# Mixture of experts: the gates' products behind the first gated unit's six products

**Trace summary.** The page is one execution under the profiler, slowest core; times in us unless marked ns, Lnnn a source line. Parts: engine busy times, 40 slices in busy tenths (PEclk is TensorE's granted clock), DMA queues, the critical chain, the costliest instruction groups (busy, mean ns, idle before and its releaser), DMA issues. The chain is left out here.

```text
span 444.1 us, 8796 instructions; the slowest of 8 cores (438.2 to 444.1 us)
## 1 busy us (share of the span) xinstructions
PE 407.4 (92%) x3260; PEld 290.9 (65%) x3260; DVE 309.9 (70%) x712; ACT 261.3 (59%) x488; POOL 134.5 (30%) x192
## 2 busy tenths in 40 slices
PE   8999899999999999957999997999979998879995
PEld 8546455544555544326788877798757997648984
DVE  5467688999999995014755765677989556998444
ACT  3465677777786877934535442445557753489432
POOL 4539903213054220307000002000856101973010
PEclk9999999999999999985999998799969999999999
DMA  4313523022151510308650000000000000000000
GB/s 106 103 40 72 104 22 77 11 67 61 18 125 37 118 49 3 81 1 222 177 174 1 1 1 1 1 0 3 1 0 1 0 2 2 0 1 1 2 1 24
DMA packets 19164, 19.02 MB, mean 43 GB/s; under 512 B 11159, under 2 KB 16328, under 8 KB 19122
## 3 DMA queue, kind: packets, MB, share of 16 engines
q1 hardware_dynamic: 15362, 12.02, 10.4%
q0 software_dynamic: 3712, 6.41, 7.0%
q10 hardware_dynamic: 48, 0.03, 0.0%
HBM read 11.84 MB, written 0.79 MB: 28 GB/s over the span
## 5 line engine op out<-in xcount | busy, mean ns | idle before, releaser
L921 DVE TENSOR_REDUCE a1m_maxima<-a1m_side 128x1 f32<-128x512 f32 (+1 forms) x208 | 126.3, 666 | 18.3 <-PE a1m_side L687 17.8
L863 ACT ACTIVATE a1m_probs<-a1m_score 128x1024 f32<-128x1024 f32 (+1 forms) x104 | 105.6, 1024 | 28.2 <-PE a1m_score L750 27.9
L687 PE MATMUL a1m_side<-a_k,a_q 64*128 64x512 f32 (+1 forms) x256 | 74.3, 407 | 0.4 <-DMA a_k<-a_k_lo 0.3
L750 PE MATMUL a1m_score<-a_q,a_k 64*128 64x256 f32 (+1 forms) x416 | 73.2, 308 | 0.3 <-DVE a_k_lo L471 0.3
L781 PE MATMUL a1m_o<-a1m_probs,a_v 128*9 128x256 f32 (+1 forms) x832 | 64.4, 381 | 4.3 <-ACT a1m_probs L863 2.1
L687 PEld LDWEIGHTS a1m_side<-a_k,a_q 64*128 64x128 f32 x256 | 38.7, 184 | 41.5 <-issue 20.2
L750 PEld LDWEIGHTS a1m_score<-a_q,a_k 64*128 64x128 f32 (+1 forms) x416 | 46.6, 181 | 7.7 <-issue 6.9
L341 POOL DMA_DIRECT2D a_k<-a_k_hi x28 | 14.2, 514 | 70.5 <-ACT a1m_shift_rows L836 52.3
L2042 ACT ACTIVATE arena<-e_score,e_bias_s,e_inverse_s 128x128 f32<-128x128 f32 (+1 forms) x64 | 30.1, 489 | 6.7 <-DVE e_bias_s L2184 6.5
L1757 POOL TENSOR_TENSOR e_inverse_s<-e_norms_s,t_minus_half 128x8 f32<-128x8 f32 x16 | 26.6, 1667 | 14.6 <-DVE e_norms_s L2160 14.0
L1752 POOL TENSOR_TENSOR e_rstd_s<-e_var_s,t_minus_half 128x2 f32<-128x2 f32 x8 | 5.6, 701 | 79.7 <-DVE e_var_s L2074 79.6
(11 more groups left out here) (318 smaller groups left out, 865.6 us busy)
## 6 DMA issues: line engine op xcount, KB each, us to landing
arena<-in_L_ffn_W_dram POOLq DMA_DIRECT2D x16, 128.0 KB, 3.6
m_wqkv<-in_L_ffn_wqkv_dram SPq DMA_DIRECT2D x2, 768.0 KB
a_k<-a_k_hi SPq DMA_DIRECT2D x28, 50.0 KB
a_k<-a_k_hi POOLq DMA_DIRECT2D x28, 50.0 KB, 2.5
a_k<-a_k_lo POOLq DMA_DIRECT2D x28, 50.0 KB, 3.5
a_k<-a_k_lo SPq DMA_DIRECT2D x28, 50.0 KB
m_w<-in_L_ffn_W_dram SPq DMA_DIRECT2D x1, 1364.0 KB, 7.7
a_ctx<-in_ctx_dram SPq DMA_DIRECT2D x2, 576.0 KB
```

Source lines behind the costliest of these rows:

```text
L687: mm = pe.matmul(side[bank][:, j * width:(j + 1) * width], q4[b][rows, h0 // 2 + p, qt * P:(qt + 1) * P], k4[n % SLOTS][rows, p, at:at + w ...
L750: return pe.matmul(score_ps[step % 2][0:n, cols], k4[g % SLOTS][rows, p, t * P:t * P + n], q4[b][rows, h0 // 2 + p, :], start=True, stop=True)
L863: act.activation(probs[step % NPB][0:n, :], score_ps[step % 2][0:n, :], ACT.Exp, scale=float(HD1) ** -0.5).then_inc(probs_done, 1)
L921: dve.tensor_reduce(to, from_, X, ALU.max).then_inc(max_done, 1)
```

**Timings so far.**

| | before |
|---|---|
| median of 3 runs | 446.39 us (445.71 to 448.06) |
| profiled execution | 445.93 us, span of its slowest core (core 3) 444.1 us |
| spans of the cores 0 to 7 | 438.2, 438.2, 442.8, 444.1, 442.8, 443.7, 443.1, 441.5 us |
| mean granted TensorE clock of the cores 0 to 7 | 0.981, 0.980, 0.965, 0.962, 0.965, 0.962, 0.961, 0.969 |
| TensorE busy, core 3 | 407.4 us (92%) |
| VectorE, ScalarE busy, core 3 | 309.9 us (70%), 261.3 us (59%) |

**Computes.**

```python
gate_logits = jnp.einsum('bsd,ed->bse', x, Wg)
top_v, top_i = jax.lax.top_k(gate_logits, TOP_K)          # TOP_K = 2 of 8 experts
mask = jnp.any(top_i[..., :, None] == jnp.arange(NUM_EXPERTS), axis=-2)
gating = jax.nn.softmax(jnp.where(mask, gate_logits, -jnp.inf), axis=-1)
h1 = jnp.einsum('bsd,ehd->bseh', x, W1)                   # HIDDEN = 341
h2 = jnp.einsum('bsd,ehd->bseh', x, W2)
hidden = jax.nn.silu(h1) * h2
expert_out = jnp.einsum('bseh,edh->bsed', hidden, W3)
return jnp.einsum('bsed,bse->bsd', expert_out, gating)
```

**Change tried.** The gates' products leave the `tensor` program of `gates`, and with them the waits for the gates' weights, for the free bank, and for the turned x. They are now a function of their own, which `mixture` calls behind the six products of unit 0 and ahead of the turning of the next weights. Nothing is changed on the other engines.

```diff
-        def tensor(pe):
-            pe.wait_ge(k.wg_in, 16)
-            pe.wait_ge(*self.emptied(2))
-            pe.wait_ge(*normed)
-            for t in range(NT):
-                mm = pe.matmul(self.logit_ps[:, t * NE:(t + 1) * NE], k.xnT[:, t * P:(t + 1) * P], k.wgT[:], start=True, stop=True)
-            mm.then_inc(self.logits_done, 1)
...
-        return {"gpsimd": gpsimd, "tensor": tensor, "scalar": scalar, "vector": vector, "meanwhile": meanwhile}
+        return {"gpsimd": gpsimd, "scalar": scalar, "vector": vector, "meanwhile": meanwhile}
+
+    def form_logits(self, pe):
+
+        k = self.k
+        pe.wait_ge(k.wg_in, 16)
+        pe.wait_ge(*self.emptied(2))
+        for t in range(NT):
+            mm = pe.matmul(self.logit_ps[:, t * NE:(t + 1) * NE], k.xnT[:, t * P:(t + 1) * P], k.wgT[:], start=True, stop=True)
+        mm.then_inc(self.logits_done, 1)
...
             for e, c, u in units:
                 hidden(e, c, u)
+                if u == 0:
+                    self.form_logits(pe)
                 if self.FIRST_JOBS + u < len(self.jobs):
                     self.turn(pe, self.FIRST_JOBS + u)
```

**Estimate beforehand.** TensorE was taken to bound the kernel where the change acts, nearly without idle time until about 270 us. The 0.80 us lost on its queue was priced at 0.6: 446.4 + 0.6 = 447.0 us, range 445.1 to 448.9.

**Effect.** New time over old: 1.0042, so close to no change.

| | before | after |
|---|---|---|
| median of 22 executions each | 446.48 us (445.12 to 460.35) | 448.98 us (444.89 to 480.76) |
| ratio after to before, 95% interval | | 1.0042 (1.0026 to 1.0059) |
| profiled execution | 445.93 us | 444.89 us |
| spans of the cores 0 to 7 | 438.2 to 444.1 us | 443.1, 441.2, 442.3, 442.5, 442.8, 441.7, 441.3, 442.7 us |
| TensorE busy, slowest core | 407.4 us (92%) | 405.4 us (91%) |

The change makes the kernel slower by 0.42%, about 1.9 us. The ratio leaves disturbed executions out; the median of the 20 others after the change is 448.66 us. The profiled execution after is the fastest of its 22, so its end tells nothing of the ratio. What it does show is the stretch where the change acts.

What follows compares the result with a forecast made beforehand.

Steps and rivals of the forecast that it cites:

- the price of a delayed clock: Experts' stage: light products behind heavy ones delay the clock's rise; 446.4 + 0.8 + 1.4 = 448.6 us or a little more.
- the old order hid the making of x's two parts under the gates' products: Ahead of the first unit: ScalarE and VectorE make x's parts by 206.46 and 207.18, during the gates' 1.70 us on TensorE.
- VectorE's choice of experts stayed off the path: After the gates' products: VectorE's first choice of experts, at 211.28 before, stays off TensorE's path.
- this loss costs only half at half clock: TensorE's queue at the first unit: 0.80 us lost at half clock costs only 0.40 at full clock.
- the likeliest case for the clock: First unit: the clock rises at the same moment, costing 0.40 us, or moves with the work, costing 0.80; 0.6 taken.
- strongest way to slower: Experts' stage: light products behind heavy ones delay the clock's rise by 1.4 us of full-clock work; slower by over 0.5%: 0.12.
- the slowest of eight cores averages out much of the falls at the change of stages: Change of stages (275 to 280 us): a shift under 1 us may move the half-clock fall either way, largely averaged out.

Runs made afterwards that it cites:

- the second set of the changed kernel: The changed kernel run once more, unaltered, for a second trace on the same chip as the other follow-ups: ratio 1.0039 to before, 448.87 us median of 12.

**Why the prediction was right in its range and wrong on the clock.**

The prediction gave 447.0 us, within 0.5% of before, with a range from 445.1 to 448.9. Measured was a ratio of 1.0042: 1.9 us slower instead of 0.6. The move stayed within 0.5%, and 446.4 times the ratio is 448.3, inside the range; the median of all executions, 448.98, lies just above it. The forecast itself was three times too small. The measured time lies in the range only because the range reached past 448.6 us, the price of a delayed clock, which the forecast did not build on.

The main cause of the measured outcome: with the gates' light products (8 columns each) between the wide products (512 columns) of the first gated unit, unit 0, and the next ones, TensorE's clock rose to full 3.2 us later in the stage, 7.8 to 9.2 us after unit 0's first product on all eight cores instead of 3.0 to 4.9. The experts' stage, from the turning of x to the last mixing, became 1.78 us longer, most of it by this. With the same light products added to the kernel before, at that place and with no new idle time, the rise was late on six of eight cores (7.6 to 9.2 us) and that kernel was slower by 1.27%. With wide products of the same 1.7 us at that place it stayed at 3.9 to 5.3 us, and that kernel was slower by 0.27% only. With the gates' products put behind unit 2 it stayed at 3.1 to 5.6 us, and the experts' stage was 1.37 us shorter than after the change. For the whole time the proof is weaker: this last variant was still 0.29% slower than before (1.3 us; 95% interval 0.01% to 0.57%). By the middle values only 0.6 of the 1.9 us went away with the late rise, and the two intervals overlap, so how much of the whole it makes is not shown.

Step by step:

- That the old order hid the making of x's two parts under the gates' products was right. The second product was forecast 0.90 us earlier and came 0.99 earlier; the turning of the next weights was forecast 0.80 us later and came 0.74 later; VectorE's choice of experts stayed off the path, at 7.21 us after the turning of x before and after.
- That this loss costs only half at half clock is in keeping with the size of the stage, not tested alone: 3.16 us more at half clock are 1.58 us of full-clock work, and the 0.74 us lost on the queue at half clock 0.37, together 1.95, against 1.78 measured for the stage.
- The step that failed is the likeliest case for the clock, that it rises at the same moment or moves along with the work, which gave 0.4 to 0.8 us. The rise came 3.2 us later, four times as much as the work moved. The prediction had this as its strongest way to slower, "the light products behind the heavy ones delay the rise of the clock", priced at 1.4 us and 448.6 us in all. This mechanism was right, and its chance was put too low. The price came out near the measured one (the variant with the gates' products behind unit 2 gives 1.37 us for the stage, some 0.3 more without a wait of its own), but that was luck. The 1.4 us were read from windows in which core 3 lost more than core 0 before the change. The work of core 3 stood 2.3 us later there, by each core's own times (the turning of x at 204.07 and 201.74). Counted from the turning of x its clock rose only 0.44 us later, which is 0.2 us of full-clock work; the rest of the 1.4 is the later start and no delayed rise.
- That the slowest of eight cores averages out much of the falls at the change of stages was half right. In the first trace after the change the fall lasted 3.4 us on every core; before, it was missing on two cores and lasted 6.8 us on one and 10.2 on five (from the last mixing to the end 168.97 us on average instead of 170.04). But the metric is the slowest core. Taking span times (1 - clock) as the full-clock time that a core lost, 18 of 160 cores lost 20 us or more in the 20 executions after the change, and 3 of 200 in 25 executions of before. One such core sets the time of all eight: the 11 executions that had one took 448.5 to 450.7 us, the 9 others 444.9 to 447.9. In the second set of the changed kernel it was 15 of 96 cores, and 9 of 12 executions.
- Over all these executions the change costs the mean core 1.5 to 1.9 us of span (443.42 and 443.81 us on average, before 441.89), and it makes the time spread. With the gates' products behind unit 2, and so with an early rise, the mean core still took 442.88 us, 1.0 more than before, but only 1 of 72 cores lost 20 us or more. So about 0.5 to 0.9 us of the mean core went away with the late rise, and the cores that lose 20 us or more became rare. That did not bring the time back: the eight executions of this variant without such a core took 445.7 to 449.7 us.

The granted clock had two levels, 0.50 and 1.00 (a mean between them is a stretch in which it changed), and wide products stood 0.43 us apart at the one and 0.23 at the other. The Trainium skill, "TensorE: Matmul & The Clock Gate", section "What's actually happening", says that TensorE's clock is gated by how busy it has been of late, at two levels. The traces agree. With the same instructions ahead, the cores of one execution of the kernel before rose between 3.0 and 4.9 us after the first product. The same section says that the watching runs on its own, not from the start of the kernel, so that the moment of the rise varies. The traces agree with that too.

What stays open: which property of the light products matters. They have 8 columns, their time goes into loading 128 columns of weights for each (the eight loads took 2.04 us on core 0 after the change), and they are fp32 where the wide ones are in two parts; no run separates these. Open is also what else the change costs. In 25 executions of before, 61 of 200 cores lost under 11 us of full clock over the span, as the two cores without a fall at the change of stages did in the trace (8.5 us). After the change none of 160 did, with wide products added 7 of 88, and with the gates' products behind unit 2 only 2 of 72. So these good cores become few with any of the changed orders, with an early rise as well, and no run shows why. Which cores lose 20 us or more was seen, not steered: in two traces it was the core with the latest rise (9.4 and 9.2 us after its first product) that also had a fall of the clock of about 10 us at the change of stages, against 3.4 us on most others. A late rise alone does not bring that fall: a core of the first trace after the change rose 9.2 us after its first product and fell for 3.4 us, and a core of the kernel with light products added rose after 3.0 us and fell for 10.2.

**What to carry to other kernels.**

Behind a wait, while TensorE still runs at half clock, the order of its queue can move the rise of the clock. Here eight 8-column matmuls left the rise early (3.0 to 5.6 us after the first wide product) when they stood ahead of the wide ones, where they filled the wait, or behind three units of them, at full clock; between the first two units they put it off to 7.8 us and more. In another kernel, try such products at these places and look at the rise. Price such a move by where the clock rises on every core, counted from the start of the work and not from the start of the span, and not by the distance on the queue alone: here 0.74 us of queue became 1.8 us of stage. And where the slowest of eight cores is the metric, count how many cores lose an unusual amount of clock over several executions; one profiled execution may be the fastest of all, as here.

**What the runs showed of the hardware that was not expected.**

- The same 1.7 us on the queue, at the same place: eight 8-column matmuls put off the rise of the clock by about 4 us on six of eight cores, four 512-column matmuls on none.
- Idle time of TensorE ahead of the first wide product (1.42 us) did not put the rise off by more than some tenths: with the gates' products behind unit 2 it came 3.1 to 5.6 us after that product, against 3.0 to 4.9 before.
- With the rise the fall at the change of stages 60 us later changed too; what ties them was not tested. In the kernel before, the full-clock time lost in 262 to 290 us was 0.00 on two cores, 3.4 on one and 5.1 on five; in the two traces of the changed kernel it was 1.6 to 1.8 on fifteen cores and 5.1 on one.
